# Feed-forward phase: the first down step in two halves around an up tile, and two copies moved ahead of gate and product

## The edit

The order of work changes in three places; no instruction is added but for the waits that go with it.

- TensorE, batches 1 to 3: `down(b, 0)` is issued in two halves. Row tiles 0 and 1 follow `up(b, 2)` and wait for all but two of the split tiles of the batch before; row tiles 2 and 3 follow `up(b, 3)` and wait for all of them; `down(b, 1)` then follows at once. The count `down_done` goes up after the second half.
- ScalarE, batch 0, f = 3 and 4: the two `last_tile_hi` stand before the silu.
- VectorE, batch 0, f = 3 and 4: the two `last_split` stand before the product.

```diff
             for f in range(2, FT):
-                silu(0, f)
                 if f in (3, 4):
                     last_tile_hi(2 * (f - 3))
                     last_tile_hi(2 * (f - 3) + 1)
+                silu(0, f)
                 high_half(0, f)
...
             for f in range(2, FT):
-                product(0, f)
                 if f in (3, 4):
                     last_split(2 * (f - 3))
                     last_split(2 * (f - 3) + 1)
+                product(0, f)
                 low_half(0, f)
...
-            def down(b, f):
+            def down(b, f, tiles=range(TT)):
                 if first(b):
                     at_least(pe, w_done, made_after([f // GT * 3 + 2]))
                 pe.wait_ge(h_lo_done, FT * b + f + 1)
                 hi, lo = m.parts[f // GT][2]
-                for t in range(TT):
+                for t in tiles:
                     cols = slice(t * P, (t + 1) * P)
                     last = product3(pe, ps[:, t, :], (h_hi[:, f % 2, cols], h_lo[:, f % 2, cols]),
                                     (hi[:, f % GT, :], lo[:, f % GT, :]), f == 0, f == FT - 1)
-                last.then_inc(down_done, 1)
+                if tiles[-1] == TT - 1:
+                    last.then_inc(down_done, 1)
...
                 transposes(b - 1)
-                for f in range(2, FT):
+                up(b, 2)
+                pe.wait_ge(tile_done, TT * b - 2)
+                down(b, 0, range(2))
+                up(b, 3)
+                pe.wait_ge(tile_done, TT * b)
+                down(b, 0, range(2, TT))
+                down(b, 1)
+                for f in range(4, FT):
                     up(b, f)
-                    if f == 2:
-                        at_least(pe, tile_done, TT * b)
                     down(b, f - 2)
```

## What the kernel has to compute

```python
def _binary_diff_weight(w, base):
    d = w - base
    coeff = jnp.mean(jnp.abs(d))
    return base + coeff * jnp.sign(d)
W1 = _binary_diff_weight(w1, mean_w1)
W2 = _binary_diff_weight(w2, mean_w2)
W3 = _binary_diff_weight(w3, mean_w3)
gate = jnp.einsum('bsh,ih->bsi', hidden_states, W1)
up = jnp.einsum('bsh,ih->bsi', hidden_states, W3)
h = jax.nn.silu(gate) * up
return jnp.einsum('bsi,hi->bsh', h, W2)
...
x = _layernorm(x + _L0_attn_ref(x, ...), axis=-1)
x = _layernorm(x + _L0_ffn_ref(x, ...), axis=-1)
x = _layernorm(x + _L1_attn_ref(x, ...), axis=-1)
x = _layernorm(x + _L1_ffn_ref(x, ...), axis=-1)
```

## Where the time went without the edit

| | |
|---|---|
| time, median of 3 runs | 1749.3 us (1741.62 to 1753.17) |
| time of the profiled execution | 1755.19 us |
| span of the profiled execution | 1753.4 us |
| TensorE matmul busy | 1557.8 us (89%) |
| VectorE busy | 972.3 us (55%) |
| ScalarE busy | 727.5 us (41%) |
| GpSimd busy | 836.6 us (48%) |
| mean granted TensorE clock | 0.955 |

### One profiled run, no edit

The page is one execution under the profiler, slowest core; times in us unless marked ns, Lnnn a source line. Parts: engine busy times, 40 slices in busy tenths (PEclk is TensorE's granted clock), DMA queues, the critical chain, the costliest instruction groups (busy, mean ns, idle before and its releaser), DMA issues. The chain is left out here.

```text
span 1753.4 us, 26241 instructions
## 1 busy us (share of the span) xinstructions
PE 1557.8 (89%) x9634; PEld 1055.1 (60%) x9634; DVE 972.3 (55%) x1752; ACT 727.5 (41%) x1298; POOL 836.6 (48%) x1070
## 2 busy tenths in 40 slices
PE   6779998899887789999999999867999999989786
PEld 4445555565554477878878878634565565555365
DVE  6566667567555667541321413466666766756547
ACT  3356646556644534321121212124654653644410
POOL 5236537537434747786284482331441531631233
PEclk9899999999998989999999999979999999999898
DMA  5455556565676483230130240345334445356531
GB/s 183 140 125 144 141 135 160 146 171 141 163 216 172 136 270 109 84 108 6 59 104 7 94 141 6 101 135 151 105 98 118 114 118 143 104 168 184 138 121 72
DMA packets 160400, 220.48 MB, mean 126 GB/s; under 512 B 16657, under 2 KB 122385, under 8 KB 156305
## 3 DMA queue, kind: packets, MB, share of 16 engines
q1 hardware_dynamic: 151312, 187.61, 37.9%
q0 software_dynamic: 5120, 29.36, 5.2%
q10 hardware_dynamic: 3840, 1.84, 0.4%
HBM read 151.91 MB, written 66.06 MB: 124 GB/s over the span
## 5 line engine op out<-in xcount | busy, mean ns | idle before, releaser
L925 DVE TENSOR_REDUCE m_a_fm<-banks 128x1 f32<-128x512 f32 (+1 forms) x512 | 278.8, 548 | 140.8 <-PE banks L1197 140.8
L1191 PE MATMUL banks<-m_a_ks,m_a_qs 96*128 96x512 bf16 (+3 forms) x1024 | 259.7, 310 | 40.0 <-DVE m_a_fm L925 23.6
L1236 PE MATMUL banks<-m_a_qs,m_a_ks 99*128 99x512 bf16 (+3 forms) x1024 | 235.1, 307 | 36.7 <-DMA m_a_qs<-m_a_mneg 31.3
L925 DVE TENSOR_REDUCE m_a_bm<-banks 128x4 f32<-128x512 f32 x256 | 175.4, 685 | 123.4 <-PE banks L1197 121.8
L784 ACT ACTIVATE m_a_pt<-banks 128x512 f32<-128x512 f32 x256 | 152.1, 594 | 181.5 <-PE banks L1242 179.9
L1236 PEld LDWEIGHTS banks<-m_a_qs,m_a_ks 99*128 99x128 bf16 x1024 | 91.1, 99 | 208.6 <-issue 99.7
L786 ACT ACTIVATE m_a_pt<-banks 128x768 f32<-128x768 f32 x256 | 207.4, 810 | 3.7 <-PE banks L1242 3.5
L1266 PE MATMUL banks<-m_a_pt,m_a_vaug 128*17 128x512 f32 (+3 forms) x2048 | 179.2, 445 | 4.7 <-ACT m_a_pt L786 2.7
L122 PE MATMUL banks<-m_x_hi,m_part 128*128 128x512 f32 x448 | 177.3, 396 | 5.8 <-DVE m_pl L1674 5.8
L124 PE MATMUL banks<-m_x_hi,m_part 128*128 128x512 f32 x448 | 175.7, 392 | 0.0
L123 PE MATMUL banks<-m_x_lo,m_part 128*128 128x512 f32 x448 | 175.6, 392 | 0.0
(11 more groups left out here) (245 smaller groups left out, 3278.0 us busy)
## 6 DMA issues: line engine op xcount, KB each, us to landing
m_a_qs<-q_planes SPq DMA_DIRECT2D x64, 192.0 KB
m_a_ks<-k_planes SPq DMA_DIRECT2D x64, 192.0 KB
x<-m_y SPq DMA_DIRECT2D x44, 256.0 KB, 3.1
m_a_wpiece<-in_w SPq DMA_DIRECT2D x84, 128.0 KB, 3.6
m_a_wpiece<-in_mean_w SPq DMA_DIRECT2D x84, 128.0 KB, 6.9
m_raw<-in_w SPq DMA_DIRECT2D x21, 512.0 KB, 8.2
m_raw<-in_mean_w SPq DMA_DIRECT2D x21, 512.0 KB, 8.2
q_planes<-m_pl SPq DMA_DIRECT2D x24, 384.0 KB, 2.8
```

What stands on the lines that cost most here:

```text
L925: dve.tensor_reduce(out, ps[0][:, c0:c0 + n * k].rearrange("p (a k) -> p a k", k=k), AX.X, ALU.max).then_inc(s_read, 1)
L1191: return pe.matmul(ps[0][:, S_AT[i]:S_AT[i] + P * (i + 1)], qs[0:ROWS, q % RING, c0 + i * P:c0 + (i + 1) * P], ks[0:ROWS, q % RING, c0:c0 ...
L1236: return pe.matmul(ps[1][:, ST_AT[j]:ST_AT[j] + T - P * j], ks[0:rows, q % RING, c0 + j * P:c0 + (j + 1) * P], qs[0:rows, q % RING, c0 + P ...
```

## Forecast, written ahead of the run

TensorE sets the feed-forward's pace, its matmuls interrupted only by five waits. Terms of 11.8 + 5 + 4 us come to near 21, kept as 20, giving 1729 us, between 1720 and 1741; chance of faster by over 1%: 0.57.

## Timing with the edit

The kernel now needs 1.0% less time.

| | before | after |
|---|---|---|
| time, median of 10 runs each | 1747.95 us | 1729.75 us |
| ratio, with its 95% interval | | 0.9900 (0.9879 to 0.9921) |
| profiled execution | 1755.19 us | 1741.67 us |
| span of it | 1753.4 us | 1739.9 us |

The kernel is faster by 1.0%, which is 17.5 us of 1747.95 (13.8 to 21.1); the two medians lie 18.2 us apart.

The account below looks back on a forecast made before the run.

Parts of the forecast that it names:

- the wait for the split tiles: Feed-forward, batches 1 to 3: three TensorE waits, 11.8 us in all, should all go with the down step in halves.
- The margin: Batch 1: the last split, near 766.7, is ready 3 us before it is wanted, behind some 6.8 us of other matmuls.
- The feared shift of the wait to silu and product of tile 2: Their later release holds up(b, 4), clock falls, only batch 0 gains: about 1746 us; chance given for within 1%: 0.40.
- The slow matmuls behind the waits: Behind the split-tile waits, about eight matmuls take 0.64 instead of 0.39 us; roughly 1.7 us, three times, 5 us, should go.
- The step that failed: Batch 0: the wait at f = 4 goes, 2.67 us, with its clock about 4 us of gain.
- The wait at intermediate tile 3: Batch 0, f = 3: stays, as the copy waits for the store of the rows, landing near 647.5, whatever the silu's place.
- The wait at tile 4: Batch 0, f = 4: the 2.67 us should go, as nothing but the silu, held back by a down step, keeps the copies.

## Looking back

### Why the prediction was right, and in which step it was not

The forecast was 1729 us, 20 us less than before, by 11.8 us of waits and 5 us of slow matmuls in batches 1 to 3 and 4 us in batch 0; measured were 1729.75 us against 1747.95 us, 17.5 us less (13.8 to 21.1). The larger chance was put on faster by over 1%; the ratio of 0.9900 (0.9879 to 0.9921) stands on that very line.

**The main cause: the wait for the split tiles is hidden.** Before, the TensorE stood still three times, 11.8 us in all, until the third and the fourth row tile had gone through two pairs of buffers, whose stores had to land first. With the first down step in two halves, the TensorE has 6.8 us of other work in that time (the first half from 775.15, the second from 781.95 in batch 1). Two runs show that this is the cause. With only the down step split, and batch 0 as before, the kernel took 0.9912 of the time before (0.9881 to 0.9942), 15.4 us less, and no wait on the split tiles was left in its trace. With the whole order of the change but the first half waiting for all four tiles, it took 1.0004 (0.9972 to 1.0035), and 10.6 us of the wait were back.

**The margin.** The forecast was that the last split would be ready 3 us before the second half. In the trace it ended at 777.98 and the second half began at 781.95, 4.0 us later. The feared shift of the wait to silu and product of tile 2 did not come: that product ended at 784.89, and the up tile that needs it began at 786.03 without a wait.

**The slow matmuls behind the waits.** They were put at 1.7 us a wait, 5 us in all. When 17 unused matmuls filled the wait, the work behind it began at most 0.3 us sooner, but ran at the higher clock (matmuls 0.23 us apart, not 0.43), and the kernel was faster by 4.7 us (1.0 to 8.4); batches 2 and 3 took 1.8 and 1.6 us less in the trace. The Trainium skill, in "TensorE: Matmul & The Clock Gate", Part 1, says that "the default state is throttled, and activity releases the throttle". This trace agrees: behind matmuls whose results nothing reads, the next ones took 0.39 us each, against 0.64 us behind the idle 4.0 us.

Together, batches 1 to 3 took 17.5 us less in the trace with only the down step split (367.08 to 349.61 us), against 16.8 us foretold; in that of the whole change they took 15.7 us less, as batch 1 there began with a slow stretch behind a new wait, told below.

**The step that failed: batch 0 was to give about 4 us.** It gave 1.9 us in the trace of the change. With only the copies and splits of the last attention rows moved, the kernel took 1.0015 of the time before (0.9984 to 1.0045), so that 4 us lie outside the interval. One part of this step held, two did not.

- The wait at intermediate tile 3 stayed, as foretold, for the reason foretold: the copy waited 3.99 us for the store of the rows. It was 2.37 us instead of 3.13.
- The wait at tile 4 was to go, as if only the silu held the copies. It fell from 2.67 to 1.51 us: the copy began at 669.22, but the split stood behind VectorE's weight pieces until 671.15. In the other three traces with the copies moved it was 1.31 us, 0.23 us and nothing, so between 1.2 us and all of it went: the silu was a part of what held the copies, and not nothing but the silu.
- The larger miss: what batch 0 gained met a limit that the sum did not have. GpSimd loads x for batch 1 behind two pieces of dequantising, and before the change that load arrived with nothing to spare (issued at 737.00, batch 1 at 744.43). As the TensorE came earlier, it waited 3.12 us for the load and the clock fell behind this wait. Batch 0 thus gained 0.8 and 1.2 us of waits and some 3.3 us of slow matmuls, and lost 3.1 us at its end. With the load issued by SyncE as soon as the last up tile of batch 0 was done, the wait was gone; that names its cause. Batch 0 took 110.13 us there instead of 113.46, though the trace also lacks the wait of 1.51 us at tile 4. Whether the kernel as a whole gets faster by it was not resolved (0.9900 of before, 0.9864 to 0.9935, the same as without it).

That the slow matmuls of batch 0 went is not shown to be the work of the change. Behind its two waits (2.37 and 1.51 us) the matmuls took 0.39 to 0.40 us from the second on. But with batch 0 left as it was and only the later waits filled, they did so behind the old 3.13 us as well, and with the load moved to SyncE a slow stretch of seven followed a wait of 2.29 us.

So the main term was right in mechanism and size, and the total came out near because the failed term was small. That 1729 and 1729.75 us lie so close is luck: the forecast took 20 us off a time before of 1749.3 us, and what came was 17.5 us off one of 1747.95 us.

### What to carry to other kernels

A wait on a hand-off through few buffers is hidden by splitting the consumer along the same tiles and putting independent work between the parts; a test that restores the one wait and keeps the order shows whether that was the reason. When a term of a gain moves one engine forward in one stage, look up what is loaded for the next stage, who issues the load and how much that load had to spare: with no slack, the gain is waited for again. An idle TensorE cost the wait and, behind each of the eight waits of 3.87 to 4.00 us seen here, some 1.7 us or more of matmuls at the lower clock, so a wait that can't be hidden may be worth filling.

### What the runs showed that was not expected

An idle of 4.00 us cost about 5.7 us, an estimate: with the wait filled by unused matmuls, a batch was 1.6 to 1.8 us shorter. Not every wait had this tail, and its length does not say which. In the trace of the change the matmuls stayed at 0.39 to 0.40 us behind 2.37 and 1.51 us; behind 3.12 us the first five took up to 0.50 us and the next eight 0.60 to 0.63 us. Behind 3.13 us in batch 0, nine were slow in the trace of before and none in that of the filled waits. Behind 2.73 us at the start of batch 1's down step, eight were slow with only the copies moved, and none with the whole order but the wait kept. What decides it stays open.

GpSimd's pieces, which set the load of batch 1, are stretched by VectorE's work on the weights. In the timeline of after:

```profile
661.73 1.07 POOL L1530 TENSOR_SCALAR m_f_code<-m_f_idx 128x256 f32<-128x256 int32 x1
...
663.43 1.76 DVE L1649 TENSOR_TENSOR m_raw<-m_raw,m_raw 128x1024 f32<-128x1024 f32 x1
...
664.20 1.93 POOL L1530 TENSOR_SCALAR m_f_code<-m_f_idx 128x256 f32<-128x256 int32 x1
```

The same GpSimd instruction takes 1.07 us, and 1.93 us beside a VectorE instruction with both inputs in SBUF. The Trainium skill, "SBUF — State Buffer", section "Who interferes with whom", says that such a VectorE instruction contends with a GpSimd instruction that reads SBUF; the two durations agree, though no run here took VectorE's work away to prove it.

The same unchanged code ahead of the feed-forward ended up to 13 us apart from trace to trace (628.58 to 641.83 us). A change of 5 us inside one phase shows in that phase's own length, and hardly in the time of the kernel with this many runs.
